# The reads of the relative scores as one DMA of 64 partitions per queue and unit, in place of two of 32 partitions

## The chip, the cores and the metric

The kernel runs on all 8 cores of one Trainium2 chip. Each core works on its own eight sequences; no core waits for another. The metric is the device time of the slowest core, in microseconds (us). The profile shown is one execution, and its rows are of the slowest core of it (core 2) unless a heading says otherwise.

## The reference, cut to what matters

A decoder layer of three parts: causal self-attention with relative scores, cross-attention, and a mixture of eight small experts of which two are used. The change is in the first part, where the score of query i and key j gets a term that depends on j - i:

```python
x = x + attn(layernorm(x), ...)      # x: (64 sequences, 64 tokens, 128 features), 16 heads of 8
    scores = einsum('bhid,bhjd->bhij', q, k)
    rel = einsum('bhid,pd->bhip', q, rel_key)
    rel_idx = clip(j - i + p - 1, 0, p - 1)
    bias = take_along_axis(rel, rel_idx, axis=3)
    logits = where(j <= i, (scores + bias) * hd ** -0.5, -inf)
    out = softmax(logits) @ v
x = x + xattn(layernorm(x), ctx, ctx, ...)
x = x + ffn(layernorm(x), Wg, bg, W1, W2)
```

## The kernel before, in words

**Tiles.** A core's 512 tokens are four units (`NU` = 4) of 128 rows, and each unit is four blocks (`NB` = 4) of 32 queries (`BLOCK`), one block per sequence. Units 0 and 1 hold the first 32 tokens of the sequences, and so look at 32 keys; units 2 and 3 hold the last 32 and look at 64 keys (`KEYS`). The scores of one unit are 128 rows by 16 heads by 32 or 64 keys, so 512 or 1024 floats to a row.

**The skew through memory.** The term of query i and key j is the entry j - i of the query's relative products, so row i has to be shifted by i. The kernel does that with DMA alone. PE multiplies queries and relative keys into `ps` (L1147). DVE adds the mask and writes `relst` (L780, `relative`). SP writes `relst` to the scratch buffer `rel_scratch` in HBM, 128 rows of a fixed pitch (`write_relative`, L371; one write for units 0 and 1, two for 2 and 3). Then `read_relative` reads the scratch back into `relsh` with a row step that is one element less than the pitch, so each row comes back one element further on. A block of 32 rows is read with one such step; the next block starts at a whole multiple of the pitch again. SP reads blocks 0 and 1 (L380) and ACT reads blocks 2 and 3 (L551), each block as a DMA of its own, and both wait first for `relative_written[u]`. Every one of the four DMAs adds 16 to `relative_read[u]`.

**Who waits.** DVE adds `relsh` to the scores in `ps` (`add_relative(u)`, L789) once `relative_read[u]` has reached 64, and PE may then use the four banks for the next unit (L1176). Of SP's queue, `load_experts` waits for `relative_read[3]` as well, and then loads the experts' weights `w1` and `w2` (L358 and L359; the profile names both `w`). PE centres `w1` in `centre_experts` (L1116).

**Order.** Every engine runs a list that is written out by hand, in order, and it stops at a wait. On SP: the loads, the write of unit 0, of unit 1, the read of unit 0, the two writes of unit 2, the first write of unit 3, the read of unit 1, the second write of unit 3, the reads of units 2 and 3, the experts, the four stores. On ACT the reads of units 0, 1, 2 and 3 stand between its own evictions and exponentials; the read of unit 3 stands behind `exponentials(ATT, 0, 0)`. On DVE `add_relative(3)` stands ahead of the rest of the kernel and four operations (maxima of unit 2, sums and normalising of unit 0) lie between it and `add_relative(2)`. On PE `stay_busy` (L1063) is a number of products of zeros at places where PE would be idle.

Of the kernel before, what the change touches and what calls it, by code (L numbers as in the profile page):

```python
# [25 lines left out]
BLOCK = 32  # L26
NB = 128 // BLOCK
# [3 lines left out]
GROUPS = ((0, 576), (576, 1152), (1152, 2240), (2240, 3328))  # L31
# [62 lines left out]
def build():  # L94
# [13 lines left out]
    relD = nc.dram_tensor("rel_scratch", [128 * GROUPS[-1][1]], F32, kind="Internal")  # L108

    stack = ExitStack()  # L110
    with stack:
        def sb(name, shape, dt=F32):
            return stack.enter_context(nc.sbuf_tensor(name, shape, dt))

        def sem(name):
            return stack.enter_context(nc.semaphore(name))
# [44 lines left out]
        relsh = sb("relsh", [128, GROUPS[-1][1]])  # L161
# [64 lines left out]
        relative_read = [sem(f"relative_read{n}") for n in range(len(GROUPS))]  # L226
# [71 lines left out]
        def unit(a, u):  # L298
            return NU * a + u + 1
# [27 lines left out]
        def waits_once(engine):  # L327
            seen = {}

            def once(semaphore, count):  # L330
                if seen.get(semaphore.name, 0) < count:
                    engine.wait_ge(semaphore, count)
                    seen[semaphore.name] = count
            return once
# [3 lines left out]
        @block.sync  # L338
        def _(sp):

            def load_tokens(h):
                sp.dma_start(X[:, 2 * h:2 * h + 2, :], x_in[:, 2 * h:2 * h + 2, :]).then_inc(x_landed[h], 16)

            def load_qk_weights():
                sp.dma_start(wall[:, ATT, 0:2, :], w_in[ATT, :, 0:2, :]).then_inc(qk_weights_landed, 16)

            def load_vo_weights():
                sp.dma_start(wall[:, ATT, 2:4, :], w_in[ATT, :, 2:4, :]).then_inc(vo_weights_landed, 16)

            def load_cross_weights():  # L350
                sp.dma_start(wall[:, XATT, :, :], w_in[XATT]).then_inc(cross_weights_landed, 16)

            def load_row():
                sp.dma_start(row[:, :], row_in).then_inc(row_landed, 16)

            def load_experts():
                sp.wait_ge(relative_read[len(GROUPS) - 1], NB * 16)
                sp.dma_start(w1[:, :], w1_in).then_inc(experts_landed, 16)  # L358
                sp.dma_start(w2[:, :, :], w2_in).then_inc(experts_landed, 16)  # L359

            def write_relative(n):

                u, k = STEPS[n]
                sp.wait_ge(relative_masked, n + 1)
                first, end = GROUPS[u]
                if KEYS[u] == S:
                    first, end = (first, first + HALF) if k == 0 else (first + HALF, end)
                if end == GROUPS[u][1]:
                    sp.wait_ge(constants_made, 5 + NU)
                pitch = GROUPS[u][1] - GROUPS[u][0]  # L370
                sp.dma_start(bass.AP(relD, 128 * GROUPS[u][0] + first - GROUPS[u][0], [[pitch, 128], [1, end - first]]),  # L371
                             relst[:, first:end]).then_inc(relative_written[u], 16)

            def read_relative(u):

                sp.wait_ge(relative_written[u], KEYS[u] // 32 * 16)
                first, end = GROUPS[u]
                width = end - first - PAD
                for b in range(NB // 2):
                    sp.dma_start(relsh[b * BLOCK:(b + 1) * BLOCK, first:first + width],  # L380
                                 bass.AP(relD, 128 * first + b * BLOCK * (end - first) + BLOCK - 1,
                                         [[end - first - 1, BLOCK], [1, width]])
                                 ).then_inc(relative_read[u], 16)

            def store(u):
                sp.wait_ge(result_done, u + 1)
                sp.dma_start(out[:, u, :], yst[:, u, :]).then_inc(stored, 16)

            load_tokens(0)
            load_qk_weights()  # L390
            load_vo_weights()
            load_cross_weights()
            load_row()
            write_relative(0)
            write_relative(1)
            read_relative(0)
            write_relative(2)
            write_relative(3)
            write_relative(4)
            read_relative(1)  # L400
            write_relative(5)
            read_relative(2)
            read_relative(3)
            load_experts()
            store(0)
            store(1)
            store(2)
            store(3)
            sp.wait_ge(stored, 16 * NU)
# [122 lines left out]
        def _(act):  # L532
            A = nc.scalar
            once = waits_once(act)
# [10 lines left out]
            def read_relative(u):  # L545

                act.wait_ge(relative_written[u], KEYS[u] // 32 * 16)
                first, end = GROUPS[u]
                width = end - first - PAD
                for b in range(NB // 2, NB):  # L550
                    act.dma_start(relsh[b * BLOCK:(b + 1) * BLOCK, first:first + width],  # L551
                                  bass.AP(relD, 128 * first + b * BLOCK * (end - first) + BLOCK - 1,
                                          [[end - first - 1, BLOCK], [1, width]])
                                  ).then_inc(relative_read[u], 16)

            def warm_up():
                once(constants_made, 1)
# [98 lines left out]
            queries(ATT, 3)  # L656
            values(LOW)
            read_relative(0)
            keys(1)
            biases()  # L660
            read_relative(1)
            cross_keys()
            read_relative(2)
            keys(2)
            values(ATT)
# [63 lines left out]
        def _(dve):  # L729
            v = nc.vector  # L730
            once = waits_once(dve)
# [52 lines left out]

            def add_relative(u):
                dve.wait_ge(scores_done, unit(ATT, u))
                once(relative_read[u], NB * 16)
                n = KEYS[u]
                v.tensor_tensor(SS[:, u, 0:H * n].rearrange("p (r c) -> p r c", r=NR), ps[:, 0:NR, 0:NY * n],  # L789
                                relsh[:, START[u]:START[u] + H * n].rearrange("p (r c) -> p r c", r=NR),  # L790
                                ALU.add).then_inc(relative_added, 1)
# [137 lines left out]
            keys(1)  # L929
            relative(3, 1)  # L930
            add_relative(0)
            maxima(ATT, 0, 0)
            keys(2)
            add_relative(1)
            maxima(ATT, 1, 0)
            keys(3)
            subtract(ATT, 1, 0)
            add_relative(2)
            maxima(ATT, 2, 0)
            maxima(ATT, 2, 1)  # L940
# [444 lines left out]
```

## Time and profile before

| What | us |
|---|---|
| median of 3 runs | 73.32 |
| lowest and highest | 73.06, 73.49 |
| the profiled execution, its own time | 73.49 |
| its span on core 2, first to last instruction | 71.6 |
| so outside the span | 1.9 |

Busy shares of the span: PE 82%, DVE 68%, ACT 53%, POOL 41%. The page reads as follows: the share of an engine is an average over stages with different limits, so the stage in which a change lies is read by itself, from the timelines of the queues and from the chain of work that ended last. In the rows, `SPq` and `ACTq` are the queues of SP and ACT when they issue a DMA; `DMA` is the time between issue and landing.

### The profile page before, as it was taken

Reading aid. Unit: us, or ns where it says so; the run is one execution under the profiler, and the core shown is the slowest. Engines: PE = TensorE matmul, PEld = TensorE weight load, DVE = VectorE, ACT = ScalarE, POOL = GpSimd, SP = SyncE. Lnnn points to the kernel's source line nnn. Section 1 sums busy time; section 2 is a strip of 40 time slices with the busy share of each in tenths; the row PEclk is TensorE's granted clock in tenths of the full one; section 3 lists DMA queues with packets and bytes.
Section 4 is the critical chain, followed back from the end, with each engine's and each line's share of the span. In section 5 each row is a group of like instructions: output and inputs, shape, how many; then the busy total and the mean of one; then the engine's idle time right before and its main releaser. Section 6 shows DMA issues by size and latency. Waiting matters only on the chain.

```text
span 71.6 us, 3247 instructions; the slowest of 8 cores (69.8 to 71.6 us)
## 1 busy us (share of the span) xinstructions
PE 58.5 (82%) x1208; PEld 37.4 (52%) x1208; DVE 49.0 (68%) x141; ACT 38.0 (53%) x84; POOL 29.3 (41%) x65
## 2 busy tenths in 40 slices
PE   0999997899688587487989857998989999989930
PEld 0333485644237335265675415775757657378920
DVE  2876624449334959999767899586887789788320
ACT  0520233930507566688663467869789934863300
POOL 5828200500399500949742656003244168870000
PEclk9999999999999999999999999999999999999999
DMA  0797203578978991081000000000000000000302
GB/s 0 216 198 144 109 9 116 196 132 326 209 167 207 208 247 46 15 257 48 0 0 0 9 0 0 0 9 0 9 0 5 9 0 0 0 0 2 83 2 73
DMA packets 3521, 5.46 MB, mean 76 GB/s; under 512 B 561, under 2 KB 1714, under 8 KB 3506
## 3 DMA queue, kind: packets, MB, share of 16 engines
q1 hardware_dynamic: 2690, 3.93, 20.6%
q10 hardware_dynamic: 816, 1.32, 7.9%
q8 instruction: 10, 0.16, 1.1%
q14 instruction: 5, 0.04, 0.3%
HBM read 3.29 MB, written 1.97 MB: 73 GB/s over the span
## 4 chain that ended last, share of the span: by engine, by line
PE 38%; DMA 20%; DVE 10%; issue 10%; ACT 8%; POOL 6%; SPq 3%; ACTq 1%; DVEq 0%; POOLq 0%
PE ps L1063 8%; DMA relsh<-rel_scratch 8%; DMA rel_scratch<-relst 7%; DMA w<-W 5%; PE ps L1240 4%; PE ps L1147 4%; PE ps L1176 3%; DVE relst L780 3%; PE ps L1213 3%; PE ps L1184 3%; PE ps L1198 3%; PE ps L1133 3%; PE ps L1100 2%; DVE SS L815 2%; PE ps L1126 2%
## 5 line engine op out<-in xcount | busy, mean ns | idle before, releaser
L1063 PE MATMUL ps<-zeros 128*128 128x512 bf16 x28 | 10.0, 497 | 2.0 <-POOL relst L422 2.0
L481 POOL TENSOR_TENSOR SS<-SS,negm 128x512 f32<-128x512 f32 x6 | 6.2, 1044 | 11.4 <-ACT SS L612 5.8
L617 ACT ACTIVATE P<-SS 128x512 f32<-128x512 f32 x14 | 8.8, 632 | 1.9 <-POOL SS L481 1.6
L1184 PE MATMUL ps<-tab,P 128*128 128x128 f32 x56 | 8.2, 277 | 0.7 <-ACT P L617 0.3
L622 ACT COPY PT<-ps 128x512 f32<-128x512 f32 x12 | 6.9, 587 | 3.2 <-PE ps L1184 3.0
L1176 PE MATMUL ps<-Ky,Q 32*32 32x256 f32 (+1 forms) x256 | 5.8, 359 | 2.7 <-DVE SS L789 2.0
L1184 PEld LDWEIGHTS ps<-tab,P 128*128 128x128 f32 x56 | 6.2, 141 | 1.9 <-issue 1.5
L780 DVE TENSOR_TENSOR relst<-ps,tab 128x512 f32<-128x512 f32 x6 | 4.1, 690 | 4.5 <-PE ps L1147 4.5
L1198 PE MATMUL ps<-V,PT 128*32 128x18 f32 (+1 forms) x448 | 6.3, 188 | 0.8 <-ACT PT L622 0.7
L1198 PEld LDWEIGHTS ps<-V,PT 128*32 128x32 f32 x448 | 5.0, 112 | 3.3 <-issue 2.7
L443 POOL TENSOR_TENSOR rstd<-veps,nhalf 128x1 f32<-128x1 f32 (+1 forms) x10 | 6.0, 598 | 1.5
L1063 PEld LDWEIGHTS ps<-zeros 128*128 128x128 bf16 x28 | 3.1, 119 | 6.4 <-issue 5.8
L600 ACT COPY xnT<-ps 128x128 f32<-128x128 f32 x12 | 3.1, 265 | 5.7 <-PE ps L1126 5.6
L440 POOL TENSOR_SCALAR veps<-mv 128x1 f32<-128x1 f32 (+1 forms) x10 | 2.6, 261 | 7.5 <-DVE mv L759 7.5
L802 DVE TENSOR_REDUCE negm<-ps 128x8 f32<-128x512 f32 x8 | 5.1, 674 | 0.7 <-PE ps L1176 0.5
L471 POOL TENSOR_TENSOR X<-X,rep 128x128 f32<-128x128 f32 x8 | 3.7, 457 | 4.5 <-ACT rep L575 4.3
L789 DVE TENSOR_TENSOR SS<-ps,relsh 128x512 f32<-128x512 f32 (+1 forms) x4 | 3.8, 954 | 2.0 <-DMA relsh<-rel_scratch 2.0
L1176 PEld LDWEIGHTS ps<-Ky,Q 32*32 32x32 f32 x256 | 2.4, 103 | 4.6 <-issue 4.1
L764 DVE TENSOR_SCALAR xn<-X,mv,rstd 128x128 f32<-128x128 f32 x8 | 3.6, 460 | 1.4 <-POOL rstd L443 1.4
L606 ACT ACTIVATE Q<-ps,tab 128x128 f32<-128x128 f32 x8 | 3.0, 369 | 2.9 <-PE ps L1133 2.9
L1226 PE MATMUL ps<-w1c,xnT 128*128 128x512 f32 x8 | 4.3, 624 | 0.0
L798 DVE TENSOR_REDUCE negm<-SS 128x8 f32<-128x512 f32 (+1 forms) x6 | 4.0, 683 | 0.3
(86 smaller groups left out, 118.8 us busy)
## 6 DMA issues: line engine op xcount, KB each, us to landing
rel_scratch<-relst SPq DMA_DIRECT2D x4, 288.0 KB, 4.0
rel_scratch<-relst SPq DMA_DIRECT2D x2, 256.0 KB, 4.1
relsh<-rel_scratch SPq DMA_DIRECT2D x4, 128.0 KB, 3.6
relsh<-rel_scratch ACTq DMA_DIRECT2D x4, 128.0 KB, 4.5
w<-W SPq DMA_DIRECT2D x2, 256.0 KB, 3.4
wall<-W SPq DMA_DIRECT2D x2, 128.0 KB, 4.0
cxT<-ctxT ACTq DMA_DIRECT2D x1, 256.0 KB, 6.9
wall<-W SPq DMA_DIRECT2D x1, 256.0 KB, 6.6
```

Of the source, the lines that this page charges most:

```text
L443: g.tensor_tensor(rstd[:, u:u + n], veps[:, u:u + n], nhalf[:, :].broadcast_to([128, n]), ALU.pow).then_inc(deviation_done, n)
L481: g.tensor_tensor(scored, scored, negm[:, u, mine].unsqueeze(2).broadcast_to([128, HALF // n, n]), ALU.add).then_inc(subtracted_by_pool, 1)
L617: A.activation(P[:, u, half(k)], SS[:, u, half(k)], ACT.Exp, scale=HD ** -0.5 if a == ATT else 1.0).then_inc(exponentials_done, 1)
L622: A.copy(PT[:, u, half(k)], bank("probs_T", a, u, k)).then_inc(probs_moved_by_act, 1)
L780: v.tensor_tensor(relst[:, first:first + HALF].rearrange("p (r y j) -> p r y j", r=nr, j=n), quad(n)[:, k * nr:(k + 1) * nr, :, :], maskne ...
L798: v.tensor_reduce(negm[:, u, mine], by_head(SS, u, KEYS[u])[:, mine, :], AX.X, ALU.max, negate=True).then_inc(maxima_done, 1)
L802: v.tensor_reduce(negm[:, u, heads(k)].rearrange("p (r y) -> p r y", y=NY), quad(S)[:, 2 * k:2 * k + 2, :, :], AX.X, ALU.max, negate=True) ...
L1063: m.matmul(ps[:, into, :], zeros[:, 0:128], zeros[:, :], start=True, stop=True)
L1176: last = m.matmul(ps[mine, r, 0:NY * n], Q[rows, u, mine], of, start=True, stop=True)
L1184: last = m.transpose(bank("probs_T", a, u, k)[:, n * 128:(n + 1) * 128], P[:, u, c:c + 128], ident)
L1198: last = m.matmul(ps[first:first + BLOCK, BANK["attend", a, u], g * w:(g + 1) * w], PT[:, u, g * 128 + first:g * 128 + first + BLOCK], V[n ...
L1226: m.matmul(bank("up", u), xnT[:, tokens(u)], w1c[:, :], start=True, stop=True).then_inc(up_done, 1)
```

## The change

The two reads of 32 partitions that each queue issues per unit become one of 64 partitions. Its source in HBM has three levels (2 blocks a whole block apart, 32 rows a pitch less one apart, then the row), its destination is 64 partitions. The semaphore is waited for at 32 in place of 64, as there are now two DMAs per unit. Nothing is moved to another place.

```diff
             def load_experts():
-                sp.wait_ge(relative_read[len(GROUPS) - 1], NB * 16)
+                sp.wait_ge(relative_read[len(GROUPS) - 1], 2 * 16)
...
-                for b in range(NB // 2):
-                    sp.dma_start(relsh[b * BLOCK:(b + 1) * BLOCK, first:first + width],
-                                 bass.AP(relD, 128 * first + b * BLOCK * (end - first) + BLOCK - 1,
-                                         [[end - first - 1, BLOCK], [1, width]])
-                                 ).then_inc(relative_read[u], 16)
+                sp.dma_start(relsh[0:NB // 2 * BLOCK, first:first + width],
+                              bass.AP(relD, 128 * first + BLOCK - 1,
+                                      [[BLOCK * (end - first), NB // 2], [end - first - 1, BLOCK], [1, width]])
+                              ).then_inc(relative_read[u], 16)
...
-                for b in range(NB // 2, NB):
-                    act.dma_start(relsh[b * BLOCK:(b + 1) * BLOCK, first:first + width],
-                                  bass.AP(relD, 128 * first + b * BLOCK * (end - first) + BLOCK - 1,
-                                          [[end - first - 1, BLOCK], [1, width]])
-                                  ).then_inc(relative_read[u], 16)
+                act.dma_start(relsh[NB // 2 * BLOCK:NB * BLOCK, first:first + width],
+                              bass.AP(relD, 128 * first + NB // 2 * BLOCK * (end - first) + BLOCK - 1,
+                                      [[BLOCK * (end - first), NB // 2], [end - first - 1, BLOCK], [1, width]])
+                              ).then_inc(relative_read[u], 16)
...
             def add_relative(u):
                 dve.wait_ge(scores_done, unit(ATT, u))
-                once(relative_read[u], NB * 16)
+                once(relative_read[u], 2 * 16)
```

On SP, from the row's load to the experts' weights, the difference of the two programs is this (a row is a line, the operation, the tile written and the one read, and the shape; `w` are the experts' weights):

```order
 L354 DMA row_s<-row 1x264
 L371 DMA rel_scratch<-relst 128x576 x2
-L380 DMA relsh<-rel_scratch 32x512 x2
+L379 DMA relsh<-rel_scratch 64x1x512
 L371 DMA rel_scratch<-relst 128x512
 L371 DMA rel_scratch<-relst 128x576
 L371 DMA rel_scratch<-relst 128x512
-L380 DMA relsh<-rel_scratch 32x512 x2
+L379 DMA relsh<-rel_scratch 64x1x512
 L371 DMA rel_scratch<-relst 128x576
-L380 DMA relsh<-rel_scratch 32x1024 x4
+L379 DMA relsh<-rel_scratch 64x1x1024 x2
```

Nothing moved on SP; eight reads have become four, and the writes of units 2 and 3 still stand behind the reads of units 0 and 1. On ACT, from the values of the first units to the second eviction of `probs_T`, the program before is this:

```order
L589 COPY V<-ps 32x32x8 x4
L551 DMA relsh<-rel_scratch 32x512 x2
L570 ACTIVATE kraw<-ps,tab 128x128
L575 COPY rep<-ps 128x264
L551 DMA relsh<-rel_scratch 32x512 x2
L563 ACTIVATE kraw<-ps,tab 128x512
L551 DMA relsh<-rel_scratch 32x1024 x2
```

And with the change, on the same stretch of ACT (lines behind the edit have numbers lower by 2):

```order
L587 COPY V<-ps 32x32x8 x4
L549 DMA relsh<-rel_scratch 64x1x512
L568 ACTIVATE kraw<-ps,tab 128x128
L573 COPY rep<-ps 128x264
L549 DMA relsh<-rel_scratch 64x1x512
L561 ACTIVATE kraw<-ps,tab 128x512
L549 DMA relsh<-rel_scratch 64x1x1024
```

Here too each pair has become one, at the same place between the same evictions.

## Rows read from the trace of the kernel before

**Rows 1.** Page, part 2: TensorE's granted clock in 40 slices.
```profile
PEclk9999999999999999999999999999999999999999
```

**Rows 2.** Chain that ended last, in time: start us, us, what.
```profile
23.36 0.34 ACTq L551
...
23.72 5.59 DMA relsh<-rel_scratch
...
29.38 0.35 SPq L358
...
29.78 3.90 DMA w<-W
```

**Rows 3.** Timeline of PE: start us, us, engine, line, operation, count, idle before.
```profile
33.92 1.10 PE L1116 MATMUL ps<-w,centre 128*128 128x512 f32 x2 [0.32 <-DMA w<-W]
```

**Rows 4.** Timeline of DVE, same columns: the adding of `relsh`.
```profile
26.63 1.23 DVE L789 TENSOR_TENSOR SS<-ps,relsh 128x1024 f32<-128x1024 f32 x1 [0.89 <-DMA relsh<-rel_scratch]
...
29.72 1.22 DVE L789 TENSOR_TENSOR SS<-ps,relsh 128x1024 f32<-128x1024 f32 x1
```

**Rows 5.** Timeline of SP, same columns.
```profile
13.52 0.79 SPq L380 DMA_DIRECT2D relsh<-rel_scratch  x2
14.45 3.03 SPq L371 DMA_DIRECT2D rel_scratch<-relst  x3
17.57 0.88 SPq L380 DMA_DIRECT2D relsh<-rel_scratch  x2
```

**Rows 6.** Instructions on the tile `relsh`: durations and issue to landing.
```profile
L551 ACTq DMA_DIRECT2D relsh<-rel_scratch x8: 308/404/456, 13.5 to 23.7; - x8
L380 SPq DMA_DIRECT2D relsh<-rel_scratch x8: 302/414/432, 13.5 to 23.7; - x8
...
DMA to landing us min/median/max: 2.4/3.6/5.6
```

**Rows 7.** Page, part 3: DMA queue (q1 is SP's, q10 ACT's): packets, MB, share.
```profile
q1 hardware_dynamic: 2690, 3.93, 20.6%
q10 hardware_dynamic: 816, 1.32, 7.9%
```

**Rows 8.** Page, part 6: DMA issues, KB of each, us to landing.
```profile
relsh<-rel_scratch SPq DMA_DIRECT2D x4, 128.0 KB, 3.6
relsh<-rel_scratch ACTq DMA_DIRECT2D x4, 128.0 KB, 4.5
...
relsh<-rel_scratch ACTq DMA_DIRECT2D x4, 64.0 KB, 3.6
relsh<-rel_scratch SPq DMA_DIRECT2D x4, 64.0 KB, 3.0
...
row_s<-row SPq DMA_DIRECT2D x1, 1.0 KB
```

**Rows 9.** Busy time in stretches: length, five engines, clock, DMA share, GB/s.
```profile
12.00:13.00 1.00, 0.79 (x14) 0.63 (x21) 0.69 (x1) 0.48 (x2) 0.00 (x0) 1.00 0.74 283
...
24.00:25.00 1.00, 0.99 (x34) 0.51 (x35) 1.00 (x2) 0.36 (x1) 0.21 (x1) 1.00 1.05 221
31.00:32.00 1.00, 0.85 (x9) 0.69 (x7) 1.00 (x4) 1.00 (x2) 0.14 (x1) 1.00 0.95 315
```

**Rows 10.** Core 4, the same columns.
```profile
20.00:21.00 1.00, 1.00 (x34) 0.34 (x34) 0.32 (x1) 0.00 (x0) 1.00 (x3) 0.50 0.98 195
```

**Rows 11.** Core 4, timeline of PE.
```profile
20.55 1.89 PE L1063 MATMUL ps<-zeros 128*128 128x512 bf16 x4
22.36 1.47 PE L1095 MATMUL ps<-wall,cxT 128*64 128x64 f32 x32
```

**Rows 12.** Core 2, timeline of PE over the same work.
```profile
20.56 1.04 PE L1063 MATMUL ps<-zeros 128*128 128x512 bf16 x4
21.53 1.15 PE L1095 MATMUL ps<-wall,cxT 128*64 128x64 f32 x32
```

## The prediction

> **What bounds the kernel now.** I read the chain that ended last first, because the change lies in one stage and the busy shares of the page are averages over all of them. The reader is to see that the chain goes through these very reads [rows 2]: ACT issues its first read of unit 3 at 23.36, the reads land until 29.32 (23.72 + 5.59), SP, which has waited for them, then issues `w1` and `w2` at 29.38 and 29.78, these land at 33.68, and PE can centre the experts at 33.92. PE had stood idle for 0.32 us there, for that landing [rows 3]. The second view is the timeline of DVE: it adds unit 2's scores at 26.63 after a wait of 0.89 for a landing, and unit 3's at 29.72 [rows 4], 0.40 behind the landing at 29.32, busy with other work till then. So the last reads have a slack of a third of a microsecond on either way out of them, to PE by the experts' weights and to DVE by the sum. Whatever makes `relative_read[3]` full later than 29.3 moves nearly everything from 29.4 on, and as the engines work in order, this is over 40 us of the kernel's span.
>
> The third view is the queues themselves. The page counts packets [rows 7], and with the list of issues [rows 8] its numbers come apart exactly. ACT's queue carries three loads of 128 rows and eight reads of 32 rows: 3 x (128 + 16) + 8 x (32 + 16) = 432 + 384 = 816. SP's carries sixteen DMAs of 128 rows (X, three of `wall`, six writes, two of `w`, four stores), eight reads of 32 rows and the row's load: 16 x 144 + 8 x 48 + 2 = 2304 + 384 + 2 = 2690. So a DMA makes one packet for each row and one more on each DMA engine that it runs on: 16 of these for the DMAs with 128 and with 32 rows, but only one for `row_s`, which has one row of 264 floats. The number of engines isn't always 16; it goes with the count of the pattern's outermost level.
>
> **The change, part by part.** *Removed: eight issues and eight DMAs.* An issue takes 0.41 us (the medians of ACT's and SP's eight are 404 and 414 ns) [rows 6]. Four go from each queue. Of ACT's, the issuing overlaps its next instruction's run, so they cost it little; only the last pair counts, as the second read of unit 3 leaves 0.36 us (23.72 - 23.36) behind the first [rows 2]. Taken alone this brings the landing, the experts and PE's start forward by 0.36, of which 0.32 can be used [rows 3].
>
> *Changed: how a read is spread over the DMA engines.* Its destination has 64 partitions, but its source now has 2 blocks as outermost level, then 32 rows. No DMA of the trace has two different outermost counts, so I bound this from both sides: 16 engines if the 64 (or the 64 rows in all) decide, 2 if the smaller outermost count does. The nearest row is the row's load, whose 264 floats would have been enough to cut for many engines and which yet ran on one, as its outermost count is 1 [rows 7, 8]. A count of 2 is much nearer to that than to 32. I take 2 engines, and since the unused engines would be the same for both queues if a DMA starts at the first one, I take the same 2 for SP's and ACT's reads.
>
> The Trainium skill ("DMA: Bandwidth & Descriptors", the section on why a DMA increments its semaphore by 16) says that the number of engines is the largest up to 16 that divides the outermost sizes, other than 1, of both patterns, and on these queues the lowest-numbered ones are used; its rules for kernel authors warn of an outermost dimension under 16 for this reason. By that rule, 2 and 64 give 2, for both queues on the same pair. The packet counts of this trace agree with it for 128, 32 and 1 [rows 7, 8].
>
> *The price of it.* What an engine moves comes from the stretches [rows 9]: 283 GB/s at a share of 0.74 is 283 / (0.74 x 16) = 23.9 GB/s for one engine while it is busy; 315 at 0.95 is 20.7; 221 at 1.05, in the thick of reads and writes, is 13.2. With two engines at work a core asks HBM for an eighth of what it did, so I take the least crowded, 23.9, and keep 13.2 as the far end. Units 0 and 1 read 4 x 64 KB = 256 KB each, units 2 and 3 4 x 128 KB = 512 KB each [rows 8], in all 1.573 MB. Over two engines this is 1573 / (2 x 23.9) = 32.9 us, where now the four units' reads land one upon the other from 13.5 to 29.3. SP's four writes that stand behind the read of unit 0 (128 rows by twice 512 and twice 576 floats, 1.114 MB) leave a sixteenth each on these two engines, in the same line: 1114 / 16 / 23.9 = 2.9 us. The reads of units 0 and 1 are issued at 13.52 and 17.57 [rows 5], so the two engines have work without a break: the second is queued before the first, 262 KB / (2 x 23.9) = 5.5 us from 15.7 on, is through at 21.2. The last write of unit 3 stands behind SP's share of those two reads (2.7 us of each engine for each) and the other writes, with itself 8.3 us; if the two queues take turns, that is 16.6 us and it lands at about 32.5, when most of unit 2's reads are still to come. So there is no break there either. An issue-to-landing of 2.4 us at the least [rows 6] holds 0.2 of transfer (two rows of 2 KB), so 2.2 us is fixed. The last read lands at 13.5 + 2.2 + 32.9 + 2.9 = 51.5 in place of 29.3: later by 22.2 us.
>
> What hides it? Nothing that stands behind `add_relative(3)` on DVE can start, and between it and `add_relative(2)` there are four operations that took until 29.7 from 26.63, 3.1 us, while the two landings are 8 us apart (unit 2's reads, 512 KB, take a third of the 32.9, and unit 3's follow). Work of unit 2 on PE and ACT gets ahead, but DVE's row of sums and maxima behind unit 3 does not, and SP's loads of `w` keep their 4.4 us from landing to landing. So the whole 22.2 lies on the path. PE also stands nearly still for two stretches of many microseconds. In this trace its clock is full in every slice [rows 1], its gaps being filled. Core 4 shows the low clock: 0.50 of the 2.4 GHz level, so 1.2 GHz, in a stretch [rows 10], and there four products of zeros took 1.89 in place of 1.04 and the values' products 1.47 in place of 1.15 [rows 11, 12], 1.2 us in all. I add 1.2 for one such stretch once PE resumes, and keep 0 and 3 as ends.
>
> **Sum.** 22.2 + 1.2 = 23.4 us over the profiled execution's 73.49 gives 96.9; the median of the runs, 73.32, stands 0.17 lower, so 96.7.
>
> **The rivals.** *It does what it says: 16 engines as before.* For it: the destination is 64 adjoining partitions, and the rows of a read are the same 64 packets. Then the two halves arrive with one issue less, and the gain is the 0.32 of PE's wait at most; against it a pattern of three levels may take longer to issue. 73.49 - 0.32 and the 0.17 give 73.0; from 72.7 to 73.8. This is the case that ends on the other side, and it decides by one number: if the engines that a read runs on are 16, the whole 22 us are gone. A second sentence of the Trainium skill goes that way ("DMA: Bandwidth & Descriptors", rules for kernel authors): join many small transfers into one large, as under 64 KB it is mostly overhead. The 64 KB reads here land in 3.0 to 3.6 us, the 128 KB ones in 3.6 to 4.5 [rows 8], which agrees that size is not what they pay for, and by that rule the time would be this rival's 73.0.
>
> *Two engines for each queue, but not the same two.* Then the reads take half, 16.5 us, of SP's queue 2.9 for the writes, and unit 3's write lands sooner: 13.5 + 2.2 + 16.5 + 2.9 = 35.1, later by 5.8; with a low clock for a stretch at most, 79 to 81. For it: a queue could be given engines in turn. Against it: nothing in the packets tells one engine from another, so I have no row, and starting from the first is the simplest.
>
> *Two engines, and slow ones.* At 20.7 GB/s the reads and writes take 41.3 in place of 35.8: 5.5 us more, 102.2; at 13.2 they take 64.9, 29 more, about 126. For it: the rows of 13.2 are from these reads. Against it: there sixteen engines of eight cores shared HBM, here two of each do.
>
> **How the numbers follow.** Two engines, the same for both queues, near the free rate: 0.80, around 96.7. Sixteen engines: 0.12, 73.0. Separate pairs: 0.04, 80. Slow pairs beyond the range: 0.04, from 104. The likeliest case's own range: if the busy share of 0.74 holds an eighth of waiting, an engine by itself moves 27, and 31.7 us in all in place of 35.8 with no low clock give 91.4; the rate of 20.7 and 3 us for the clock give 104. So 90.5 to 104, which leaves out the other three cases, 2 in 10. A measurement of this kernel can tell about 0.5% from no change. Of the 0.12, some 0.05 is faster by more than that (0.32 us is 0.4%, so only with a little more than I found), 0.06 within it, and 0.01 slower; with the others, faster 0.05, same 0.06, slower 0.89.
>
> **What would show it.** In the packets of the page: with two engines ACT's queue has 432 + 4 x (64 + 2) = 696 and SP's 2304 + 4 x 66 + 2 = 2570; with sixteen 752 and 2626. That settles the step on which all hangs. Then the DMA share between 20 and 50 us should be near 2/16, 0.12, at some 45 to 50 GB/s; the landing of a unit-3 read should be at 49 to 54 and DVE's sum of unit 3 right behind it; unit 0's sum at 21.5, unit 2's some 8 to 11 us ahead of unit 3's; from the experts' landing to the end the same 38 us as now, and a granted clock of half for a stretch behind the wait. The forecast is wrong if the packets are 752 and 2626, if the two queues' reads overlap in full, or if an engine moves less than 20 GB/s by itself.

## The result, and the profile after

The changed kernel takes 96.48 us (median of 4 runs, 96.20 to 96.92), the kernel before 73.34 (4 runs, 73.06 to 73.49). The ratio is 1.319, with a 95% interval of 1.312 to 1.325. The forecast was 96.7. In some executions of a kernel the cores of one die get a lower clock and take some per cent longer; the times and ratios below are of the others.

The page of the changed kernel, its slowest core (core 0): the clock in 40 slices, the DMA share and rate, and the two queues. They answer to [rows 1] and [rows 7].

```profile
span 94.3 us, 3239 instructions; the slowest of 8 cores (92.6 to 94.3 us)
...
PEclk9999999997558858855555555899999999999999
DMA  0981153641111111111110520000000000000011
GB/s 7 249 204 47 46 211 102 248 152 50 62 51 51 51 49 59 52 52 52 52 52 31 138 95 0 0 7 0 0 7 0 7 3 7 0 0 0 16 46 56
...
q1 hardware_dynamic: 2570, 3.93, 12.5%
q10 hardware_dynamic: 696, 1.32, 4.3%
```

The packet counts are the two numbers that the forecast named for two engines: 696 and 2570, where sixteen would have given 752 and 2626. The bytes are the same as before, 3.93 and 1.32 MB. From the tenth slice to the twenty-first (21 to 50 us) the DMA row stands at 1 and the rate mostly at 51 or 52 GB/s. In full numbers (stretch, its length, the five engines, clock, DMA share, GB/s):

```profile
30.00:31.00 1.00, 0.00 (x0) 0.00 (x0) 0.12 (x1) 0.57 (x1) 0.00 (x0) 1.00 0.13 51
34.00:35.00 1.00, 1.00 (x3) 0.29 (x2) 0.00 (x0) 0.96 (x2) 0.00 (x0) 0.50 0.13 53
```

A share of 0.13 of sixteen engines is two engines, busy all the time, and 51 GB/s is 25.5 GB/s for each. Both queues have reads under way there, so the two engines are the same for both. The timeline of SP shows what waits for them (start, us, engine, line, operation, count), and answers to [rows 5]:

```profile
13.53 0.60 SPq L379 DMA_DIRECT2D relsh<-rel_scratch  x1
14.24 2.39 SPq L371 DMA_DIRECT2D rel_scratch<-relst  x3
16.73 0.57 SPq L379 DMA_DIRECT2D relsh<-rel_scratch  x1
17.57 1.15 SPq L371 DMA_DIRECT2D rel_scratch<-relst  x1
25.82 7.63 SPq L379 DMA_DIRECT2D relsh<-rel_scratch  x2
51.99 0.34 SPq L358 DMA_DIRECT2D w<-W  x1
```

The first read starts as before, at 13.53 (before: 13.52). The writes of unit 2 were issued from 14.24 on, but land so late that SP issues the read at 25.82 (before: 21.04), and of unit 3 only at 33.0. The experts' weights are issued at 51.99, where they were at 29.38. DVE's sums stand right behind each landing; the answer to [rows 4]:

```profile
23.45 0.69 DVE L787 TENSOR_TENSOR SS<-ps,relsh 128x512 f32<-128x512 f32 x1 [6.01 <-DMA relsh<-rel_scratch]
...
30.88 0.69 DVE L787 TENSOR_TENSOR SS<-ps,relsh 128x512 f32<-128x512 f32 x1 [3.04 <-DMA relsh<-rel_scratch]
...
43.71 1.23 DVE L787 TENSOR_TENSOR SS<-ps,relsh 128x1024 f32<-128x1024 f32 x1 [10.15 <-DMA relsh<-rel_scratch]
...
52.02 1.23 DVE L787 TENSOR_TENSOR SS<-ps,relsh 128x1024 f32<-128x1024 f32 x1 [5.14 <-DMA relsh<-rel_scratch]
```

All 24.4 us of DVE's waits ahead of this line are for the reads (before: 2.0). The chain that ended last says the same in two of its pieces (start, us, what), which answer to [rows 2]:

```profile
17.57 15.33 DMA rel_scratch<-relst
32.98 18.95 DMA relsh<-rel_scratch
```

The last reads land at 32.98 + 18.95 = 51.93. From there to the end it is 94.3 - 51.93 = 42.4 us, and it was 71.6 - 29.31 = 42.3. So on these two cores 22.6 of the 22.7 us between the spans are ahead of that landing.

### The profile page after: what moved, and what is told of

It reads as the page before. It is cut to its first block, busy times and chain, and to the rows that moved or that the text cites. A ratio compares the mean times of both kernels' runs of the same rounds, so it can differ in the third digit from the quotient of the medians.

```text
span 94.3 us, 3239 instructions; the slowest of 8 cores (92.6 to 94.3 us)
## 1 busy us (share of the span) xinstructions
PE 64.6 (68%) x1208; PEld 41.2 (44%) x1208; DVE 49.4 (52%) x141; ACT 38.3 (41%) x84; POOL 29.2 (31%) x65
## 3 DMA queue, kind: packets, MB, share of 16 engines
q1 hardware_dynamic: 2570, 3.93, 12.5%
q10 hardware_dynamic: 696, 1.32, 4.3%
## 4 chain that ended last, share of the span: by engine, by line
DMA 39%; PE 25%; DVE 10%; issue 10%; ACT 7%; POOL 5%; ACTq 1%; DVEq 0%; POOLq 0%; SPq 0%
DMA relsh<-rel_scratch 20%; DMA rel_scratch<-relst 16%; PE ps L1196 3%; PE ps L1238 3%; DMA X<-x 3%; PE ps L1182 3%; PE ps L1211 3%; PE ps L1131 2%; PE ps L1174 2%; DVE relst L778 2%; PE ps L1114 2%; PE ps L1124 2%; POOL rstd L442 2%; DVE SS L813 1%; DVE xn L762 1%
## 5 line engine op out<-in xcount | busy, mean ns | idle before, releaser
L787 DVE TENSOR_TENSOR SS<-ps,relsh 128x512 f32<-128x512 f32 (+1 forms) x4 | 3.8, 958 | 24.4 <-DMA relsh<-rel_scratch 24.4
L1061 PE MATMUL ps<-zeros 128*128 128x512 bf16 x28 | 10.9, 532 | 2.0 <-POOL relst L421 2.0
L1182 PE MATMUL ps<-tab,P 128*128 128x128 f32 x56 | 10.1, 323 | 0.0
L1182 PEld LDWEIGHTS ps<-tab,P 128*128 128x128 f32 x56 | 8.0, 170 | 1.4 <-issue 1.1
L1196 PEld LDWEIGHTS ps<-V,PT 128*32 128x32 f32 x448 | 5.5, 121 | 3.2 <-issue 2.7
L568 ACT ACTIVATE kraw<-ps,tab 128x128 f32<-128x128 f32 x4 | 1.5, 367 | 11.2 <-DMA rel_scratch<-relst 7.8
L1205 PE MATMUL ps<-tab,on 128*128 128x128 f32 x8 | 2.6, 328 | 4.6 <-DVE on L838 4.6
L1211 PE MATMUL ps<-wall,onT 128*128 128x128 f32 x16 | 4.1, 345 | 0.4 <-ACT onT L626 0.2
```

Of the source, the lines that this page charges most:

```text
L1061: m.matmul(ps[:, into, :], zeros[:, 0:128], zeros[:, :], start=True, stop=True)
L1182: last = m.transpose(bank("probs_T", a, u, k)[:, n * 128:(n + 1) * 128], P[:, u, c:c + 128], ident)
L1196: last = m.matmul(ps[first:first + BLOCK, BANK["attend", a, u], g * w:(g + 1) * w], PT[:, u, g * 128 + first:g * 128 + first + BLOCK], V[n ...
L1211: m.matmul(narrow("project", a, u), onT[:, u, :], wo[a], start=True, stop=True).then_inc(projected, 1)
```

## The experiments

Two theories were to be told apart. The forecast's: a read runs on as many engines as the outermost count of its source has, here 2, and the two queues use the same ones. Its rivals: one large DMA per queue is slow by itself, or a source of three levels is. Each kernel was timed beside the kernel before on its chip, and the ratio is to that. In the five kernels with another pattern for the source (two levels, 16, 8 and 4 groups, pairs with 2 groups), a part of the rows comes back shifted otherwise than the reference wants; bytes and rows are the same. All together:

| Kernel | engines by the packets | ACT's and SP's packets | experts issued at | us | before, beside it | ratio (95%) |
|---|---|---|---|---|---|---|
| before | 16 | 816, 2690 | 29.38 | 73.34 | | 1 |
| the change | 2 | 696, 2570 | 51.99 | 96.48 | 73.34 | 1.319 (1.312 to 1.325) |
| two levels, 64 rows | 16 | 752, 2626 | 29.10 | 73.67 | 72.83 | 1.013 (1.006 to 1.021) |
| three levels, 16 groups | 16 | 752, 2626 | 29.06 | 73.25 | 72.83 | 1.009 (1.004 to 1.014) |
| three levels, 8 groups | 8 | 720, 2594 | 31.10 | 76.19 | 72.83 | 1.053 (1.044 to 1.062) |
| three levels, 4 groups | 4 | 704, 2578 | 36.15 | 81.18 | 72.83 | 1.120 (1.113 to 1.126) |
| pairs kept, 2 groups | 2 | 704, 2578 | 51.47 | 96.06 | 73.07 | 1.311 (1.297 to 1.325) |
| SP's reads alone | 2 and 16 | 816, 2570 | 38.90 | 83.10 | 73.07 | 1.139 (1.127 to 1.150) |
| ACT's reads alone | 2 and 16 | 696, 2690 | 38.92 | 83.43 | 73.07 | 1.140 (1.127 to 1.153) |
| units 0 and 1 alone | 2 and 16 | 756, 2630 | 36.68 | 82.54 | 73.07 | 1.125 (1.116 to 1.134) |

### A plain source of 64 rows

```diff
 # both queues' reads of the changed kernel
-    [[BLOCK * (end - first), NB // 2], [end - first - 1, BLOCK], [1, width]]
+    [[end - first - 1, NB // 2 * BLOCK], [1, width]]
```

> The changed kernel, but each read's source is a plain two-level pattern (64 rows, a constant step of the pitch less one), so still one DMA of 64 partitions per queue and unit with the same bytes and rows. The second block of each read comes back shifted by 32 elements: this part of the computation is changed, its amount is not. Theory (engines go by the outermost count, here 64): 16 engines, ACT's queue 432 + 4 x 80 = 752 packets and SP's 2626, last read landed near 29.0, time 73.0 (72.7 to 73.6), at most 0.3 us better than before. Rival (one large DMA per queue is itself what is slow, whatever its pattern): about 96.

Measured: 73.67 us, ratio 1.013. The packets are those of sixteen engines:

```profile
q1 hardware_dynamic: 2626, 3.93, 19.3%
q10 hardware_dynamic: 752, 1.32, 8.0%
```

So 64 partitions in one DMA are not slow; with the same number of DMAs, partitions and bytes, and only the shape of the source changed, 22.8 us are gone. The small part of the expectation missed: a gain of up to 0.3 us was possible by it, and a loss of about 1% came. It was run once more:

> The single read of 64 rows with a plain two-level source again (the second block of each read shifted by 32 elements). It had a ratio of 1.013 to the kernel before (1.006 to 1.021), where the rival of the prediction had 0.996. Theory: joining by itself costs nothing and gives nothing, since unit 3's read lands some 0.7 us sooner but unit 2's does not; the ratio is between 0.995 and 1.008. Rival: joining costs 1% by itself, and the ratio is again 1.01 or more.

Measured: 74.37 us (before, beside it: 73.15), ratio 1.017 (1.008 to 1.026). The loss is there a second time, so the theory written down missed and its rival's number came. The last read lands sooner (28.3 and 28.4 us, means of the eight cores, in place of 29.0), but DVE's sum of unit 3 does not start sooner (29.5 and 29.6, before 29.5), as unit 2's read lands no sooner (26.3 both times, before 26.1). So DVE has nothing to gain from it. The spans of the single cores tell where the loss sits (means over the executions, us):

| Kernel | cores at full clock (0.995 or more) | cores below it | share of cores below |
|---|---|---|---|
| joined, first run | 70.27 | 71.12 | 41% |
| before, beside it | 70.25 | 70.57 | 34% |
| joined, second run | 70.26 | 71.43 | 60% |
| before, beside it | 70.05 | 70.89 | 41% |

On cores at full clock the joined read costs 0.0 and 0.2 us, which is no more than these means are good to (0.2). The time is that of the slowest core, and so it shows mostly the cores whose clock fell. That joining costs 1% by itself is therefore not shown. In the slowest core of the second run PE's clock was low while the stage behind was under way (columns as above):

```profile
30.00:32.00 2.00, 1.49 (x50) 0.90 (x35) 1.71 (x4) 1.17 (x3) 1.72 (x2) 0.50 0.73 227
32.00:34.00 2.00, 2.00 (x10) 1.98 (x11) 1.50 (x5) 1.02 (x2) 1.00 (x1) 0.50 0.03 12
```

Why the clock falls on more of the cores with joined reads was not tested.

### Sixteen, eight and four groups of rows

The source stays at three levels, and the outermost count is the dose:

```diff
 # both queues' reads of the changed kernel; k = 16, 8, 4
-    [[BLOCK * (end - first), NB // 2], [end - first - 1, BLOCK], [1, width]]
+    [[64 // k * (end - first), k], [end - first - 1, 64 // k], [1, width]]
```

> The changed kernel, but the source has 16 groups of 4 rows as its three levels in place of 2 groups of 32 (rows 4 apart come from a whole pitch multiple, so the shift of the rows is not the reference's; bytes and rows are the same). Theory (outermost count): 16 engines, packets 752 and 2626, time 73.0 to 73.7. Rival (a source of three levels is slow in itself): about 96. A part of 1 to 2 us for a dearer issue of three levels would show between.

> As the last, with 8 groups of 8 rows. Theory: 8 engines, ACT's packets 432 + 4 x 72 = 720, SP's 2594. At 25.5 GB/s for each engine, which the changed kernel's rows show (51 GB/s at a share of 0.13), the reads take 1573 / (8 x 25.5) = 7.7 us and the writes' share on them 2.7, in sum less than the 15.8 us over which they lie in the kernel before, so the chain of writes and reads holds them as now or up to 1.5 us later: 73.3 to 75. Rival (three levels): about 96.

> As the last, with 4 groups of 16 rows. Theory: 4 engines, ACT's packets 432 + 4 x 68 = 704, SP's 2578. Reads 1573 / (4 x 25.5) = 15.4 us, writes 2.7, last landing at 13.5 + 2.2 + 18.1 = 33.8 in place of 29.3: 77.8 (77 to 80). Rival (three levels): about 96.

Measured: 73.25, 76.19 and 81.18 us. The packets give 16, 8 and 4 engines, each as expected. In the run with four, the stretches show four engines:

```profile
27.00:28.00 1.00, 1.00 (x21) 0.44 (x4) 1.00 (x2) 0.03 (x1) 0.00 (x0) 0.50 0.25 102
```

A share of 0.25 is four of sixteen, and 102 GB/s is again 25.5 for each. A third level by itself is not what costs, since with sixteen groups it is as fast as the plain source. The rule holds at 2, 4, 8 and 16. The times of the runs with 8 and 4 are both 1.2 us above the upper ends that were written down; the last reads landed at 31.1 and 36.15 in place of up to 30.8 and of 33.8. Where the landing with 4 comes from is told below, since the forecast has the same gap. With 8 the landing makes up only 0.3 of the 1.2, and the rest stays open.

The Trainium skill ("DMA: Bandwidth & Descriptors", the section on why a DMA increments its semaphore by 16) makes the number of engines the largest up to 16 that divides the outermost sizes, other than 1, of both patterns. The packet counts agree with it at all of the counts that the runs have: 1 (the row's load), 2, 4, 8, 16, 32, 64 and 128.

### The pairs kept, with two groups in each

```diff
 # both queues' reads of the kernel before
-    [[end - first - 1, BLOCK], [1, width]]
+    [[BLOCK // 2 * (end - first), 2], [end - first - 1, BLOCK // 2], [1, width]]
```

> The kernel before, its reads pairs of 32 partitions each, but the source of each is written as 2 groups of 16 rows (the second group 16 elements further on than in the reference, the bytes the same). Theory (outermost count alone, not the joining of two DMAs): two engines again, and as all bytes are the same, the time of the changed kernel, 96.5 (95.5 to 98); ACT's packets 432 + 8 x 34 = 704, SP's 2304 + 8 x 34 + 2 = 2578. Rival (the joining is what costs): 73.3.

Measured: 96.06 us, ratio 1.311, and the packets of two engines:

```profile
q1 hardware_dynamic: 2578, 3.93, 12.6%
q10 hardware_dynamic: 704, 1.32, 4.2%
```

Nothing is joined here: there are 16 reads of 32 partitions. Yet the loss is that of the change. With the plain source this closes the question from both sides: the joining is neither needed for the loss nor enough for it.

### One queue alone

The kernel before with the changed read on one queue only; the semaphore is waited for at 48.

> One part alone: SP's reads are one DMA of 64 partitions each, ACT's stay pairs of 32 partitions. Theory (SP's reads on two engines, ACT's on sixteen): SP's 786 KB over two engines at 25.5 take 15.4 us, ACT's leave a sixteenth there, 1.9, the writes 2.7; the last read lands at 13.5 + 2.2 + 20.0 = 35.7, later by 6.4: 79.7 (78 to 81). SP's packets 2570, ACT's 816. Rival (the loss is in the issue or in something that both queues share, so one queue gives half of it): about 85.

> The other part alone: ACT's reads as one DMA, SP's pairs as before. Theory: the same bytes on the two engines, 79.7; the writes now don't stand behind slow reads of their own queue, so the writes of units 2 and 3 end sooner and ACT's reads of unit 3 are held by ACT's own earlier reads alone: 78 to 80, not above the run with SP alone. ACT's packets 696, SP's 2690. If the queues had pairs of engines of their own, these two runs and the full change would be alike; as the full change has 96.5, the two losses of about 6 add to far less than its 23, which shows the pair is shared.

Measured: 83.10 and 83.43 us. Half of the bytes on the two engines cost 10.0 and 10.4 us over the kernel before beside them, all of them 23.1. If each queue had two engines of its own, the two queues' reads would overlap in the change too, and the experts would be issued near 38.9 as in either of these runs; they are issued at 51.99. The engines are shared. Both expectations were too low, by 3.4 and 3.7 us (79.7 was written, for the last landing 35.7; it was 38.9). And ACT alone was not cheaper than SP alone, so that SP's writes stand behind SP's own slow reads does not show at this dose.

### Units 0 and 1 alone

```diff
     def read_relative(u):
         ...
+        if u < 2:      # the read of the changed kernel, for units 0 and 1
+            ...
+            return
         for b in ...:  # the pair of the kernel before, for units 2 and 3
```

> The change for units 0 and 1 alone, whose own sums have slack; units 2 and 3 are read in pairs as before. Theory: the reads of units 0 and 1 take 524 / 51 = 10.3 us on the two engines, and the four writes of units 2 and 3 stand behind them on SP's queue, 2.7: unit 3's second write lands near 13.5 + 2.2 + 13 = 28.7 in place of 23.3, its reads of sixteen engines take 5.6 to 6 us as now from issue to landing: 34.5, later by 5: 78.5 (76 to 80). Rival (writes are not held by reads that stand ahead of them): units 0 and 1 late only, 73.3 to 74.5.

Measured: 82.54 us, ratio 1.125, 2.5 us above the range. A third of the bytes makes two fifths of the loss. The reads of units 2 and 3 run on sixteen engines here, but SP issues them from 26.04 on, about where the changed kernel did (25.82), where it was 21.04: the writes that they wait for stand behind the slow reads. So the rival, by which writes are not held, is out. A second loss came that was not expected. Unit 3's reads had landed by 36.68, but DVE added them 3 us later, and the wait ahead of it was for PE's scores:

```profile
31.91 0.69 DVE L801 TENSOR_TENSOR SS<-ps,relsh 128x512 f32<-128x512 f32 x1 [3.51 <-DMA relsh<-rel_scratch]
...
39.69 1.23 DVE L801 TENSOR_TENSOR SS<-ps,relsh 128x1024 f32<-128x1024 f32 x1 [0.17 <-PE ps L1188]
```

Unit 1's sum was at 31.91 (before: 23.07), and from there to unit 3's sum it is 7.8 us (before: 6.6), a chain of scores, sums and maxima on PE and DVE. Unit 3's data had been there for 3 us of it. The bound had moved from the last transfer to an earlier one, through the units' own chain.

### PE kept busy in the wait

The changed kernel with products of zeros in two of PE's long waits, to see what the low clock behind them costs. At first with 14 at the second place:

```diff
             attend(ATT, 0, 0)
+            stay_busy(34, 6)
             scores(ATT, 3)
 ...
             probs_T(ATT, 2, 1)
+            stay_busy(14, 4)
             outputs_T(ATT, 1)
```

> The changed kernel with products of zeros in PE's long waits: 34 ahead of the scores of unit 3 and 14 ahead of the outputs' transpose of unit 1. The landing of unit 3's reads stays at 52. Theory of the prediction (the low clock behind the wait costs 1.2 us): the granted clock is full from 54 on and the time falls by 1 to 1.5, to 95.2. Rival (what the low clock costs is covered, as the span behind the landing was 42.3 us in both kernels): the clock is full, the time stays within 0.5 of 96.5.

Measured: 96.79 us, ratio 1.325 (1.318 to 1.331). It did not test the question, as the zeros ended at 51.1 and the clock was at half again from 55 on, when the experts are centred. With 27 there:

> The changed kernel with 34 products of zeros ahead of the scores of unit 3, and 27 (in place of 14) ahead of the outputs' transpose of unit 1, so that PE has work up to 54, when that transpose can start. In the run with 14 the clock was full to 54.5 and half from 55 to 61, so that run did not test the low clock behind the wait. Theory of the prediction: with a full clock from 54 on, the centring of the experts takes 1.1 in place of 2.05 us, and the time falls by 1 to 1.5 against the changed kernel of this call. Rival (other work covers it): the centring takes 1.1, the time stays within 0.5.

> The changed kernel again, as the partner of the run with zeros on the same chip: 96.5 (96 to 97).

Measured: 96.26 us with zeros (ratio 1.321, 1.305 to 1.338) and 96.30 for the changed kernel (1.319, 1.310 to 1.328). The clock was full this time and PE was faster where it was meant to be. From 56 to 57 us, first with zeros and then in the changed kernel beside it:

```profile
56.00:57.00 1.00, 1.00 (x5) 0.52 (x5) 0.55 (x3) 0.63 (x1) 0.85 (x3) 1.00 0.00 0
56.00:57.00 1.00, 0.85 (x1) 0.50 (x2) 0.55 (x4) 0.72 (x2) 0.85 (x3) 0.50 0.00 0
```

Next the timeline of PE in the kernel with zeros (idle time before in brackets):

```profile
54.14 0.30 PE L1205 MATMUL ps<-tab,on 128*128 128x128 f32 x1
54.37 0.74 PE L1196 MATMUL ps<-V,PT 128*32 128x18 f32 x64
55.79 1.10 PE L1114 MATMUL ps<-w,centre 128*128 128x512 f32 x2 [0.68 <-DMA w<-W]
...
62.41 0.46 PE L1211 MATMUL ps<-wall,onT 128*128 128x128 f32 x2 [0.19 <-ACT onT L626]
...
70.45 0.63 PE L1182 MATMUL ps<-tab,P 128*128 128x128 f32 x4 [1.02 <-issue]
```

And the same work in the changed kernel:

```profile
54.38 0.45 PE L1205 MATMUL ps<-tab,on 128*128 128x128 f32 x1 [3.94 <-DVE on L838]
54.76 1.06 PE L1196 MATMUL ps<-V,PT 128*32 128x18 f32 x64
55.76 2.07 PE L1114 MATMUL ps<-w,centre 128*128 128x512 f32 x2
...
63.90 0.46 PE L1211 MATMUL ps<-wall,onT 128*128 128x128 f32 x2 [0.21 <-ACT onT L626]
...
70.75 0.60 PE L1182 MATMUL ps<-tab,P 128*128 128x128 f32 x4
```

The centring takes 1.10 in place of 2.07, and at 62.4 the kernel with zeros is 1.5 us ahead, 0.2 of it from the start. But at 70.45 PE starts the next transposes only 0.3 ahead, after a gap of 1.02 us in which it waited for nothing that the profile shows. Mean over the eight cores, DVE is 1.1 us ahead until 18 us behind the last landing, and level again (0.0) at 22. So the time that the full clock gave, 1.1 us, went again in one gap of PE. All eight cores of the kernel with zeros have this gap, at the same place of PE's program, and neither the changed kernel nor the kernel before has it. In it PE's queue holds no record at all, not even of a semaphore, for 0.9 to 1.4 us. On each core a load of 16 KB on the profile's instruction queue (q8) had begun 1.2 to 1.3 us before the gap, and the gap ended 1.3 to 1.5 us after that load was through. That points to PE waiting for its own instructions, of which the zeros had added some, and not to a limit that the layer has there; no run varied it. So this run does not tell whether the low clock's time can be had back.

The two kernels without zeros tell what it costs. Counted from DVE's sum of unit 3, on the mean of the eight cores, DVE runs level in both for 4 us; then the changed kernel falls behind, by 0.9 us at 8 us and still by 0.9 at DVE's last operations, 38 us on. In these two traces the loss of the low clock is never made good.

## Why the prediction was right

**What bounds.** The chain had the reads of unit 3 and the experts' weights on it, and the prediction took it that what lands later moves the rest. It did: 42.4 us from landing to end, 42.3 before. Right.

**The number of engines.** Taken from packets and one DMA of one row, as 2 for both queues. Shown by 696 and 2570 packets, by the share of 0.13, by the runs with 4, 8 and 16 groups, and by the queues one at a time. Right, and all of the forecast hung on it.

**The last landing.** 51.5 was forecast, 51.93 it was. That is closer than its terms. The rate of an engine was put at 23.9 GB/s and was 25.5, so reads and writes take (1573 + 139) / 51 = 33.6 us and not 35.8; the bytes are the same. The fixed part from the first issue to the last landing was put at 2.2 us, and is what is left of it: 51.93 - 13.53 - 33.6 = 4.8. These are the two mis-sized terms, 2.2 too much and 2.6 too little, and that they nearly cancelled was luck. Unit 0's reads show where the 4.8 lie: they were issued at 13.53 and DVE's wait for them ended at 23.45, 9.9 us, of which their 262 KB take 5.1; 4.8 is the rest. So it is paid once, at the start (unit 0's sum was forecast at 21.5 and came at 23.45), and from there the two engines ran all but without a break, as the forecast had it. The same 4.8 could be had from the trace of the kernel before, at this place and not from the shortest landing:

```profile
18.96 0.69 DVE L789 TENSOR_TENSOR SS<-ps,relsh 128x512 f32<-128x512 f32 x1 [1.07 <-DMA relsh<-rel_scratch]
```

There unit 0's reads were issued at 13.52 [rows 5] and DVE's wait for them ended at 18.96, 5.4 us, of which 262 KB over sixteen engines at 25.5 GB/s take 0.6; 4.8 is the rest. On the mean of the eight cores it is 4.5, and 4.4 with the change. So the trace gives no reason to put it down to the two engines. The step that was mis-sized took the shortest of sixteen landings, 2.4, for a start that was slow before the change too. The expectations of the later runs used the true rate but the old 2.2, and their landings fell short for that reason: with 4.8, four groups give 13.2 + 4.8 + (1573 + 279) / 102 = 36.2 (measured 36.15), and SP alone, whose engines also carry an eighth of ACT's 786 KB, gives 13.4 + 4.8 + (786 + 98 + 139) / 51 = 38.3 (38.9). At the start itself the run with four groups leaves 3.9 us on the mean core, so the figure is good to about a microsecond. What makes these first reads slower than the later ones was not tried.

**No cover.** Four operations lay between the sums of units 2 and 3, 3.1 us, against landings 8 us apart. Measured: DVE stood idle for 5.14 ahead of the last sum. Right. But "the whole 22.2" was a little too much: the prediction read that DVE had started 0.40 behind the landing before, and did not take this from the sum. On the mean of the eight cores the landing came 22.3 us later and DVE's sum of unit 3 only 22.0.

**The clock.** 1.2 us was added. The clock was at half when the reads landed and until 59.3, and against the kernel with zeros the local price was 1.1 to 1.3 us. Against the kernel before, counted from DVE's sum, it was 0.9, kept to the end. The term was too large by 0.3. The span behind the landing grew by less, 0.4 on the mean of the eight cores (42.3, before 41.9), only because the unused slack at the landing is in it.

**The sum.** 22.2 + 1.2 = 23.4 was forecast. Measured on the mean of the eight cores, DVE's sum of unit 3 came 21.97 us later (the landing's 22.3 less the slack) and the rest behind it took 0.77 longer: 22.7 us between the spans, and 23.1 between the medians. The number of engines, the shared pair and the path were read rightly; that the total fits within 0.3 us rests in part on terms that were off in both directions.

**The rivals.** Sixteen engines as before: out by the packets. Its own price was wrong as well: 73.0, a gain of 0.3 us, was put to a joined read on sixteen engines, and the two runs of it lose 1.3 and 1.7%. Its step that failed is that the earlier landing could be used: DVE's side, held by unit 2's landing, gained nothing. The loss sits on cores whose clock fell, and why it falls there stays open. Separate pairs: out by the two runs of one queue, though a price of 79 to 81 for half the bytes on a pair was 2 to 4 us too low, most of it the same 2.6. Slow engines: out, 25.5 GB/s each.

## What to carry to other kernels

Before you join two DMAs, look at the outermost level of both sides: it sets how many of the 16 DMA engines move the data, and a block level of 2 put in front of 32 rows turned sixteen into two. Two reads whose patterns begin with 32 rows are worth far more than one that begins with 2 blocks. The packet count of the page tells the number of engines without any timeline: rows plus one for each engine and DMA.

A transfer priced as bytes over rate needs its fixed part from a DMA at the same place in the kernel, and not from the shortest of all: here these were 4.8 and 2.2 us. And an agreement of the sum says little about either term.

## What the runs showed that was not expected

Two engines by themselves gave 25.5 GB/s each, steady, and four gave the same each. The reads of unit 0 have 4.8 us beside their transfer on the slowest core, with sixteen engines and with two alike, where the shortest read of before had 2.2. A joined read of 64 rows that does run on sixteen engines makes the kernel 1.3 to 1.7% slower than two reads of 32, although unit 3's data lands 0.7 us sooner; the loss sits on cores whose clock fell, and those at full clock lose 0.0 and 0.2 us. And the kernel with a full clock behind the wait ran 1.1 us ahead and lost it again in a gap of PE that only this kernel has, right behind a load of instructions.
